# The last chunk's low-part subtraction of xk moves from GpSimd to VectorE

## What was changed

For the last chunk of each unit alone, VectorE waits for its own pipeline to empty (a drain) and then subtracts xk_hi from xkf into xk_lo; GpSimd did it before. The other seven chunks, and xr_lo of all eight, stay as they are.

```diff
-            t4 = p.op("gpsimd", lambda e,
-                      d=xk_lo[par].ap()[:, c * 256:(c + 1) * 256],
-                      s=xkf[cp].ap(),
-                      h=xk_hi[par].ap()[:, c * 256:(c + 1) * 256]:
-                      e.tensor_tensor(d, s, h, op=OP.subtract), inc="gv")
+            if c == NCH - 1:
+                p.drain("vector")
+                t4 = p.op("vector", lambda e,
+                          d=xk_lo[par].ap()[:, c * 256:(c + 1) * 256],
+                          s=xkf[cp].ap(),
+                          h=xk_hi[par].ap()[:, c * 256:(c + 1) * 256]:
+                          e.tensor_tensor(d, s, h, op=OP.subtract),
+                          inc="vv")
+            else:
+                t4 = p.op("gpsimd", lambda e,
+                          d=xk_lo[par].ap()[:, c * 256:(c + 1) * 256],
+                          s=xkf[cp].ap(),
+                          h=xk_hi[par].ap()[:, c * 256:(c + 1) * 256]:
+                          e.tensor_tensor(d, s, h, op=OP.subtract),
+                          inc="gv")
             prev_split2[cp] = t4
             split_last[:] = [t1, t2, t3, t4]
             ch_split[c] = [t1, t2, t3, t4]
```

## The program it belongs to

```python
x = x + attn(layernorm(x))          # x is (8, 4096, 1024) float32
y = layernorm(x)
y_prev = y shifted by one row, zeros first
xr = mu_r * y + (1 - mu_r) * y_prev
xk = mu_k * y + (1 - mu_k) * y_prev
r = sigmoid(xr @ W_r.T)
k = square(relu(xk @ W_k.T))
x = x + r * (k @ W_v.T)
```

## Baseline

| | before |
|---|---|
| time, median of 2 runs | 5053.63 us (5049.78 to 5057.49) |
| time of the profiled execution | 5055.06 us |
| its span (slowest core) | 5052.6 us |
| busy: TensorE matmul | 4165.2 us (82%) |
| busy: VectorE | 1606.2 us (32%) |
| busy: GpSimd | 930.7 us (18%) |
| busy: ScalarE | 467.9 us (9%) |
| share of TensorE in the chain that ended last | 73% |
| share of VectorE in it | 12% |
| share of GpSimd in it | 4% |

### One profiled run, no edit

How to read it: one execution, slowest core, us unless ns; L and a number is a source line. 1 busy time by engine, 2 the same in 40 slices (tenths; PEclk the granted TensorE clock), 3 DMA queues, 4 the chain that set the end, 5 groups by cost and what they waited for, 6 DMA issues and landing times.

```text
span 5052.6 us, 64647 instructions; the slowest of 8 cores (5027.0 to 5052.6 us)
## 1 busy us (share of the span) xinstructions
PE 4165.2 (82%) x24576; PEld 2388.4 (47%) x24576; DVE 1606.2 (32%) x3657; ACT 467.9 (9%) x1048; POOL 930.7 (18%) x910
## 2 busy tenths in 40 slices
PE   1999999999568986899877999987757888888888
PEld 0444444444234433444433444443336777777777
DVE  1233333322232233122332223233344444434442
ACT  2000000000010111011100011110011111111111
POOL 4122222222211101101002111000332112121211
PEclk7999999999779987999988999998879999999999
DMA  5111111111443114311116121111330101101010
GB/s 151 51 63 59 62 60 61 44 43 50 133 107 60 34 34 121 47 34 34 60 41 123 11 67 34 34 47 54 73 100 28 51 33 44 51 26 51 26 43 18
DMA packets 185424, 285.92 MB, mean 57 GB/s; under 512 B 19360, under 2 KB 124064, under 8 KB 184608
## 3 DMA queue, kind: packets, MB, share of 16 engines
q1 hardware_dynamic: 98944, 192.64, 12.5%
q10 hardware_dynamic: 50688, 67.13, 3.7%
q0 software_dynamic: 35488, 22.03, 3.6%
HBM read 197.84 MB, written 100.66 MB: 59 GB/s over the span
## 4 chain that ended last, share of the span: by engine, by line
PE 73%; DVE 12%; issue 4%; POOL 4%; DMA 2%; ACT 2%; DVEq 2%; SPq 1%; ACTq 0%; POOLq 0%
PE ps_b L108 12%; PE ps_a L108 12%; PE ps_d L108 11%; PE ps_d L134 11%; PE ps_c L134 11%; PE ps_c L108 10%; DVEq L99 1%; DVE o_sb L1091 1%; DVE ploT L1057 1%; POOL plo L1032 1%; DVE of L811 1%; PE ps_c L120 1%; DVE at_bk L1203 1%; ACT p_sb L1022 1%; POOL yT_lo L376 1%
## 5 line engine op out<-in xcount | busy, mean ns | idle before, releaser
L1032 POOL TENSOR_TENSOR plo<-p_sb,phi 128x512 bf16<-128x512 f32 (+3 forms) x144 | 154.5, 1073 | 1589.5 <-DVE phi L1026 1589.5
L134 PE MATMUL ps_d<-vhiT,phiT 128*128 128x512 bf16 x544 | 223.1, 410 | 49.1 <-DVE ploT L1057 49.1
L460 POOL TENSOR_TENSOR qk_l<-qk_f,qk_h 128x512 bf16<-128x512 f32 x128 | 147.7, 1154 | 559.9 <-DVE qk_h L454 559.9
L134 PE MATMUL ps_c<-vhiT,phiT 128*128 128x512 bf16 x512 | 203.0, 397 | 48.7 <-DVE ploT L1057 48.7
L702 POOL TENSOR_TENSOR xr_lo<-xrf,xr_hi 128x256 bf16<-128x256 f32 x128 | 86.1, 673 | 844.1 <-DVE xk_hi L696 844.1
L108 PE MATMUL ps_a<-khiT,qhiT 128*128 128x512 bf16 (+2 forms) x576 | 203.3, 357 | 45.9 <-DMA qloT<-sql 45.9
L134 PE MATMUL ps_d<-vloT,phiT 128*128 128x512 bf16 x544 | 223.7, 411 | 0.0
L108 PE MATMUL ps_a<-yT_hi,wq_hi 128*128 128x512 bf16 x256 | 104.5, 408 | 142.9 <-POOL yT_lo L376 60.3
L134 PE MATMUL ps_d<-vhiT,ploT 128*128 128x512 bf16 x544 | 222.0, 408 | 0.0
L108 PE MATMUL ps_b<-khiT,qhiT 128*128 128x512 bf16 (+1 forms) x576 | 212.3, 369 | 0.0
L108 PE MATMUL ps_b<-kloT,qhiT 128*128 128x512 bf16 (+1 forms) x576 | 212.2, 368 | 0.0
(11 more groups left out here) (249 smaller groups left out, 9741.1 us busy)
## 6 DMA issues: line engine op xcount, KB each, us to landing
khiT<-skh SPq DMA_DIRECT2D x152, 128.0 KB, 3.2
kloT<-skl SPq DMA_DIRECT2D x152, 128.0 KB, 3.2
vhiT<-svh SPq DMA_DIRECT2D x76, 256.0 KB, 5.2
vloT<-svl SPq DMA_DIRECT2D x76, 256.0 KB, 5.5
sx<-x SPq DMA_DIRECT2D x32, 512.0 KB, 11.8
sx<-at_bk POOLq DMA_DIRECT2D x64, 256.0 KB, 4.6
xin<-sx SPq DMA_DIRECT2D x32, 512.0 KB, 4.2
x1c<-sx SPq DMA_DIRECT2D x32, 512.0 KB, 4.3
```

What stands on the lines that cost most here:

```text
L134: e.matmul(o, ww, mm, start=s, stop=sp),
L460: e.tensor_tensor(d, s, h, op=OP.subtract), inc="gv")
L1032: e.tensor_tensor(d, s_, h, op=OP.subtract), inc="gv")
```

## Forecast, written ahead of the run

TensorE was taken to bound the last chunk's stage of each feed-forward unit; fourteen units at 0.35 us of stall add 5 us to 5053.6, giving 5058.6 us. The prediction was 5058 us, range 5050 to 5066 us.

## On the chip

New time over old: 1.0023, so close to no change.

The changed kernel is 0.23% slower: the ratio of its time to the kernel before is 1.0023, 95% interval [1.0013, 1.0032], which is 12 us of about 5050. The plain medians, 5287.54 us (27 runs) against 5060.41 us (26 runs), can't be used for this, because many executions of either kernel were slowed by a lower granted clock on a whole die, and the ratio and all that follows leave those out. Ten times of the changed kernel stand behind the ratio, from 5059.8 to 5066.9 us. Its profiled execution took 5062.99 us, with a span of 5061.4 us.

A forecast was written before the change was run, and what follows sets the result against it.

The forecast's parts named there:

- xk_lo was not on the path: Last chunk of each unit: GpSimd runs xk_lo after xr_lo, first read eight groups later, so moving it removes nothing from the path.
- The later normalization costs: At a unit's end, the next unit's statistics start 0.57 us later, leaving an estimated 0.3 to 0.4 us TensorE stall per unit.
- VectorE's subtraction might stretch xr_lo: Beside xr_lo on the same buffers: from 0.669 to 0.984 us, 16 x 0.315 = 5 us more, 5064 us; strongest slower-side risk.
- The slack: Between the normalization's end at 4416.93 and TensorE's start of the next chunk's transposes at about 4417.2: 0.3 us.

## Looking back

### Why the prediction was right and wrong

The prediction was that the change would make the kernel 5 us slower, 5058 us, since xk_lo wasn't on the path and its new place would push the next unit's normalization 0.57 us back, 0.3 us of it slack. The measured change was 12 us, ratio 1.0023 [1.0013, 1.0032]. The mechanism was right as far as it went. What failed is the cost of the delay, taken as 5 us in all: the wait itself was sized too small, and two terms stood at nothing, the falls of TensorE's clock, the largest, and a pause of VectorE.

The main cause, outright: the subtraction stands ahead of the next unit's normalization in VectorE's program and makes it 0.52 us later, and TensorE waits for that normalization in each unit (a unit is 256 rows, some 80 us). That costs 0.43 to 0.45 us per unit. What shows it is a kernel with a copy from PSUM in the same place and xk_lo left on GpSimd: units in which TensorE's clock stays up went from 79.5 to 79.9 us to 80.0 to 80.4 us, just as with the change (80.0 to 80.3 us), and the ratio was 1.0027 [1.0010, 1.0044]. With the subtraction on VectorE but behind the normalization they were back at 79.5 to 80.1 us. The rest of the 12 us are a pause of VectorE at a place where TensorE waits for it, 0.16 us per unit in the mean, and stretches of 3.4 us in which TensorE's granted clock fell to 1.2 GHz, which became more frequent.

- **xk_lo was not on the path: right.** Giving GpSimd less to do brought nothing anywhere; TensorE's wait for k_lo, GpSimd's next work on the path, stayed at 23 us over all units.
- **The later normalization costs: right in kind, too small in size.** The delay was forecast as 0.57 us and is 0.52. The slack was forecast as 0.3 us, by subtracting the normalization's end (4416.93) from the start of the transposes that read it (4417.2, rounded). But TensorE starts about 0.15 us after VectorE's end, as the kernel after shows (4419.02 to 4419.18), and the transposes started at 4417.16 in fact. The slack was 4417.16 - 4416.93 - 0.15 = 0.08 us, and 0.52 - 0.08 = 0.44 us. The sum was not consistent either: 0.57 less 0.3 is 0.27 us, which would have been 4 us over fourteen units, and 0.35 was put in. In place of its 14 x 0.35 = 5 us the delay of the normalization is 14 x 0.44 = 6.2 us.
- **VectorE's subtraction might stretch xr_lo: right as a risk, wrong as a price.** It does, from 0.67 to 0.90 us, nearly the 0.984 us that was given as its bound. The Trainium skill, SBUF — State Buffer, section "Who interferes with whom", says that a VectorE instruction with two SBUF inputs contends with a GpSimd instruction that reads SBUF. The runs agree: the subtraction, two inputs from SBUF, gave 0.90 us, the copy with one input from PSUM 0.67 us. But the 5 us that the prediction would have added for it are not to be added: the copy without any stretch lengthened the units as much as the whole change, because the normalization, not xr_lo, ends last.
- **Left out: a pause of VectorE far from the edit.** In 6 of 13 units on every core VectorE now stands 0.44 us instead of 0.09 between two operations of a chunk in the output part, waiting for nothing that the profile shows, and TensorE's transposes there come 0.35 us later; before, there was no such pause at this place. That is 2.1 us in 13 units. The kernel with the copy in the subtraction's place has it as often; why VectorE pauses is open.
- **Left out: the clock, the largest miss.** The prediction took a TensorE stall at its own length. In this kernel the wait for k_lo, 1.6 us in each unit, is followed in some units by 3.4 us at 1.2 GHz, and such a unit is 1.65 us longer (81.32 against 79.68 us before, 81.89 against 80.23 after, in the mean). In 13 units of the profiled executions there were 8.1 such falls per core before and 11.6 after: 3.5 x 1.65 = 5.8 us of the 13.2 us by which the 13 units grew. With chunk 4 of the next unit emitted one k group earlier in both kernels, so that the k_lo wait is 3.5 us over all units instead of 23, the falls were gone (but for the last unit), and the change cost 7.3 us in 13 units, 0.56 us each; the 0.44 us of the later normalization and the 0.16 us of VectorE's pause, which the changed kernel has there too, make this up within 0.05 us.

What stays open is why the falls became more frequent. They do not simply follow a longer unit: with the subtraction behind the normalization the units without a fall were as long as before (79.69 against 79.68 us), yet there were 10.0 falls per core in the 13 units, and one core of the changed kernel stopped having them half-way and grew by 2.4 us alone. Their number depends on the core and the execution, so the share of the clock in the 12 us, 5.8 of 13.2 in the profiled execution, is no fixed number. That the normalization's delay is paid in every unit is shown; that the shift of each unit by half a microsecond changes where the clock is lost is only argued.

### What to carry to other kernels

An engine with 32% busy time can still have no room at one place: ask what follows the moved instruction in that engine's program, and who waits for that. Two short delays into the same join don't add; the path that ends last pays, so compare each with the slack, less the 0.15 us that passed here between VectorE's end and TensorE's start. With the program changed, a pause of the engine can also come to stand on the path far from the edit: compare units instruction by instruction, not only at the edit. And where the clock falls after waits, count the falls per unit before and after, and price a wait with them; moving one chunk to shorten the k_lo wait brought 0.8%, far more than all that this change was about.

### What the runs showed of the hardware that was not expected

The granted clock fell to 1.2 GHz for 3.4 us behind a wait of TensorE of only 1.6 us followed by groups with pauses of about 0.7 us, and it did so at the same place (46.7 to 48.3 us after the statistics) nine times on every core of the kernel before; with the wait at 0.2 us it never did in the 13 units. A VectorE subtraction of 0.43 us beside a GpSimd subtraction of 0.67 us made the latter 0.90 us long, while VectorE's own time stayed at 0.43. And with a drain and a subtraction, or a drain and a copy, more per unit ahead of the normalization, VectorE paused 0.35 us longer at a place some 67 us into a unit, in the same 6 of 13 units on all eight cores; in the kernel before it never did at this place.
